# First attention of a fused two-layer network: one accumulator bank copied out by VectorE, and a PSUM bank of its own for single-bank fills

### Which function is being tuned?

```python
proj = x @ W_in.T + b_in
q, k, v = ...                     # 16 heads, 2048 tokens, 64 columns each
q, k = _rope(q, sin, cos), _rope(k, sin, cos)
att = jnp.einsum('bhqd,bhkd->bhqk', q, k) * scale
att = jnp.where(mask[None, None], att, -jnp.inf)      # causal
att = jax.nn.softmax(att, axis=-1)
y = jnp.einsum('bhqk,bhkd->bhqd', att, v)
return y.transpose(0, 2, 1, 3).reshape(b, t, H * VD) @ W_out.T + b_out
```

### What was edited?

The three two-bank slots now serve only rope, max and score fills, in banks 2 to 7. The fills v, turn, den and out share bank 0, and each of them waits until the one before it has been read. The sums over the values have only bank 1: after the last value product of a chunk VectorE copies the bank to SBUF (two buffers), the first value product of the next chunk waits for that copy, and the product with the reciprocal denominator reads the copy instead of PSUM.

```diff
--- before.py
+++ after.py
@@ -175,6 +175,7 @@
 LAG = 2
 DEN_LAG = LAG + 2
 OUT_LAG = LAG + 4
+SINGLES = ("v", "turn", "den", "out")
 PAIR_COLS = 4 * P
 
 
@@ -298,7 +299,8 @@
 def attention_a(nc, const, x, n, w_pairs, bias_pairs, value_bias, out_bias, trig, opening):
     plan = attention_schedule()
     fills = [s for s in plan if s[1]]
-    fill_no = {s: i for i, s in enumerate(fills)}
+    rings = {True: [s for s in fills if s[0] in SINGLES], False: [s for s in fills if s[0] not in SINGLES]}
+    fill_no = {s: i for ring in rings.values() for i, s in enumerate(ring)}
     scores = [s for s in plan if s[0] == "score"]
     score_no = {s[2:]: i for i, s in enumerate(scores)}
     after = Counts(plan).after
@@ -337,9 +339,10 @@
         zero = s.sb("zero", [P, 2])
         log_den = s.sb("log_den", [P, CW])
         rden = s.sb("rden", [P, CW])
+        y_sum = s.sb("value_sums", [P, 2, CW])
         yv = s.sb("attended", [P, 2, CW])
         ps = s.ps("slots_and_acc", [P, 8, CW])
-        acc_y = ps[:, 2 * SLOTS:8]
+        single, acc_y = ps[:, 0:1], ps[:, 1]
         ln = opening.layernorm(ps)
 
         loaded = s.sem("weights_loaded")
@@ -358,13 +361,17 @@
         value_done = s.sem("value_products")
         added = s.sem("den_added")
         rden_done = s.sem("rden_done")
+        y_copied = s.sem("value_sums_copied")
         y_done = s.sem("attended_done")
         prepared = s.sem("ones_and_zeros_prepared")
 
         rows_of = (slice(0, KD), slice(KD, P))
 
         def slot_of(step):
-            place = 2 * (fill_no[step] % SLOTS)
+
+            if step[0] in SINGLES:
+                return single
+            place = 2 + 2 * (fill_no[step] % SLOTS)
             return ps[:, place:place + 2]
 
         def probs_of(step):
@@ -434,14 +441,15 @@
                 for step in plan:
                     kind, p = step[0], step[2]
                     if step[1]:
-                        no = fill_no[step]
-                        if no >= SLOTS:
-                            old = fills[no - SLOTS]
+                        no, one = fill_no[step], step[0] in SINGLES
+                        back = 1 if one else SLOTS
+                        if no >= back:
+                            old = rings[one][no - back]
                             if old[1] == "dve":
                                 pe.wait_ge(dve_read, after("dve_read", old))
                             else:
                                 pe.wait_ge(act_read, after("act_read", old))
-                        if no == 2:
+                        if no == 1 and not one:
                             ln.wait(pe, NC - 1)
                         sl = slot_of(step)
                     if kind == "rope":
@@ -498,13 +506,13 @@
                     elif kind == "value":
                         c, kt = step[3:]
                         pe.wait_ge(act_read, after("act_read", ("score", "act", p, c, kt)))
-                        if kt == 0 and chunk_before(p, c, 2):
-                            pe.wait_ge(y_done, after("y_done", ("den", "act") + chunk_before(p, c, 2)))
+                        if kt == 0 and chunk_before(p, c, 1):
+                            pe.wait_ge(y_copied, NC * p + c)
                         if kt == 4 * c:
                             pe.wait_ge(dve_read, after("dve_read", ("v", "dve", p, c)))
                         a = first(c, kt)
                         for h in range(2):
-                            last = nc.tensor.matmul(acc_y[KD * h:KD * h + KD, c % 2, a:],
+                            last = nc.tensor.matmul(acc_y[KD * h:KD * h + KD, a:],
                                                     v[:, kt, KD * h:KD * h + KD], probs_of(step[2:])[:, h, a:],
                                                     start=(kt == 0), stop=(kt == 4 * c + 3))
                         last.then_inc(value_done, 1)
@@ -613,11 +621,17 @@
                 dve.wait_ge(out_loaded, 32)
                 for step in plan:
                     kind, p = step[0], step[2]
+                    if kind == "value" and step[4] == 4 * step[3] + 3:
+                        c = step[3]
+                        dve.wait_ge(value_done, after("value_done", step))
+                        if chunk_before(p, c, 2):
+                            dve.wait_ge(y_done, after("y_done", ("den", "act") + chunk_before(p, c, 2)))
+                        nc.vector.tensor_copy(y_sum[:, c % 2], acc_y).then_inc(y_copied, 1)
                     if kind == "den":
                         c = step[3]
                         dve.wait_ge(rden_done, after("y_done", step))
-                        dve.wait_ge(value_done, after("value_done", ("value", None, p, c, 4 * c + 3)))
-                        nc.vector.tensor_tensor(yv[:, c % 2], acc_y[:, c % 2], rden[:], ALU.mult).then_inc(y_done, 1)
+                        dve.wait_ge(y_copied, NC * p + c + 1)
+                        nc.vector.tensor_tensor(yv[:, c % 2], y_sum[:, c % 2], rden[:], ALU.mult).then_inc(y_done, 1)
                     if kind == "turned":
                         c = step[3]
                         dve.wait_ge(swapped, after("swapped", ("rope", "dve", p, c)))
```

### What did one profiled run look like?

The page is one execution under the profiler, slowest core; times in us unless marked ns, Lnnn a source line. Parts: engine busy times, 40 slices in busy tenths (PEclk is TensorE's granted clock), DMA queues, the critical chain, the costliest instruction groups (busy, mean ns, idle before and its releaser), DMA issues. The chain is left out here.

```text
span 2568.8 us, 34860 instructions
## 1 busy us (share of the span) xinstructions
PE 2313.2 (90%) x13619; PEld 871.5 (34%) x13619; DVE 1854.5 (72%) x1623; ACT 1611.9 (63%) x1968; POOL 1060.7 (41%) x420
## 2 busy tenths in 40 slices
PE   5999999999999998885899999999999999999788
PEld 2444444444444443442222222222222222222254
DVE  5564646465555550452899999999999999999666
ACT  2333343333333333444899999999999999997633
POOL 1676767677776765000133332323333232333200
PEclk7999999999999998997899999999999999999989
DMA  3010101000010101002101011110201111010000
GB/s 97 5 38 10 31 9 31 17 23 21 19 26 14 34 2 53 36 0 74 28 14 17 13 24 19 16 16 14 30 13 17 15 16 16 14 17 7 16 2 18
DMA packets 215602, 56.63 MB, mean 22 GB/s; under 512 B 197264, under 2 KB 209296, under 8 KB 215056
## 3 DMA queue, kind: packets, MB, share of 16 engines
q1 hardware_dynamic: 214576, 54.21, 10.6%
q10 hardware_dynamic: 864, 0.20, 0.0%
HBM read 29.05 MB, written 4.19 MB: 13 GB/s over the span
## 5 line engine op out<-in xcount | busy, mean ns | idle before, releaser
L912 POOL TENSOR_TENSOR hs_exps<-hs_exps,hs_r_total 128x2560 f32<-128x2560 f32 x64 | 361.7, 5651 | 838.1 <-ACT hs_r_total L1064 838.1
L563 ACT ACTIVATE aa_probs<-aa_slots_and_acc 128x1024 f32<-128x1024 f32 (+1 forms) x320 | 286.3, 895 | 516.6 <-PE aa_slots_and_acc L494 300.3
L591 POOL TENSOR_TENSOR aa_den<-aa_den,aa_probs 128x1024 f32<-128x1024 f32 (+3 forms) x264 | 532.9, 2019 | 98.0 <-ACT aa_probs L563 75.7
L1046 ACT ACTIVATE hs_rounded<-hs_slot 128x1024 bf16<-128x1024 f32 x512 | 488.2, 1070 | 17.1 <-PE hs_slot L969 17.0
L1054 ACT ACTIVATE hs_exps<-hs_slot 128x1024 f32<-128x1024 f32 x512 | 476.3, 1054 | 20.7 <-PE hs_slot L969 20.3
L1120 DVE TENSOR_TENSOR hs_exps<-hs_exps,hs_total 128x2048 f32<-128x2048 f32 (+1 forms) x192 | 393.5, 2104 | 26.2 <-ACT hs_total L1061 26.2
L658 DVE TENSOR_REDUCE aa_part_max<-aa_slots_and_acc 128x2 f32<-128x1024 f32 (+3 forms) x288 | 304.4, 1086 | 117.6 <-PE aa_slots_and_acc L469 74.7
L969 PE MATMUL hs_slot<-l1a_q_stack,l1a_k_tile 48*128 48x512 bf16 x2048 | 354.5, 388 | 21.5 <-DMA l1a_k_tile<-part_scratch 15.2
L961 PE MATMUL hs_slot<-hs_maxima,net_w_neg_ident_bf 128*128 128x512 bf16 x1024 | 287.5, 384 | 73.7 <-DVE hs_maxima L1100 73.7
L507 PE MATMUL aa_slots_and_acc<-aa_probs,aa_values 128*64 128x512 f32 (+3 forms) x1280 | 307.7, 560 | 0.0
L1108 DVE TENSOR_TENSOR hs_part_sums<-hs_exps 128x2048 f32<-128x2048 f32 x128 | 290.1, 2303 | 8.4 <-ACT hs_exps L1054 8.4
(11 more groups left out here) (238 smaller groups left out, 2418.5 us busy)
## 6 DMA issues: line engine op xcount, KB each, us to landing
aa_across_swapped<-aa_across SPq DMA_DIRECT2D x128, 128.0 KB, 2.3
l1a_k_tile<-part_scratch SPq DMA_DIRECT2D x756, 16.0 KB
l0b_w_ff_tw<-in_ff_tw SPq DMA_DIRECT2D x2, 2048.0 KB, 10.5
l1a_v_padded<-l1a_v_by_token SPq DMA_DIRECT2D x256, 16.0 KB, 2.0
part_scratch<-ph_parts SPq DMA_DIRECT2D x8, 384.0 KB, 3.4
l1a_q_stack<-part_scratch SPq DMA_DIRECT2D x48, 64.0 KB
first_w_trig<-in_trig SPq DMA_DIRECT2D x1, 2048.0 KB, 9.6
aa_weights<-in_aa_pairs SPq DMA_DIRECT2D x8, 192.0 KB, 2.3
```

What stands on the lines that cost most here:

```text
L563: nc.scalar.activation(probs_of(step[2:])[:, :, a:], sl[:, :, a:], ACT.Exp, scale=1.0 / 8.0).then_inc(act_read, 1)
L591: nc.gpsimd.tensor_tensor(dst, dst, src, ALU.add).then_inc(added, 1)
L912: nc.gpsimd.tensor_tensor(e, e, rtot[:, None, :].broadcast_to([P, POOL_HEADS, CW]), ALU.mult).then_inc(pool_scaled, 1)
L1046: nc.scalar.activation(rounded[:, g % 2, places(j)], slot[:, no % SLOTS], ACT.Copy).then_inc(read, 1)
```

### How fast was the old version?

| what | before |
|---|---|
| median of three runs | 2572.57 us (2572.11 to 2574.88) |
| the profiled execution's own time | 2570.66 us |
| span of its trace | 2568.8 us |
| busy in the span: TensorE matmul, VectorE, ScalarE, GpSimd | 2313.2, 1854.5, 1611.9, 1060.7 us |
| 135 us of the attention (335 to 470 us), same engines | 126.89, 74.90, 52.02, 94.91 us |
| granted TensorE clock in those 135 us | 0.99 |

### Faster or slower?

Run time stayed within half a per cent, up by 0.41%.

| | median | runs | ratio to before, 95% interval |
|---|---|---|---|
| before | 2573.73 us | 2572.11 to 2576.05, 4 runs | |
| changed | 2584.48 us | 2582.64 to 2585.21, 4 runs | 1.0041 (1.0028 to 1.0053) |

The change made the kernel 10.75 us slower, 0.41%.

What follows compares the result with a forecast made beforehand. The prediction took TensorE to bound the first attention. Waits relieved by 12 us, less 3 given back, less 2 for copies, made 7 us saved, near 2565.5 us, with a range from 2554 to 2576.

Steps and rivals of the forecast that it cites:

- TensorE bounds the attention, and only its idle time can shrink: First attention: TensorE is busy 126.89 of 135 us, no product is removed, so only about 8 us idle can shrink.
- Single-bank fills out of the ring give 12 us, less 3 given back: Two-bank fills run further ahead of VectorE, relieving about half of 24.3 us; earlier TensorE waits longer at turns, some 3 us.
- The 11.3 us of the turns: TensorE's waits at the turns in the attention: claimed to be for the maxima themselves, so 11.3 us stay.
- 32 copies add 22 us to VectorE and cost 2 us: Chunk ends: 0.69 us per copy, hidden at the shown boundary; late or delaying a maximum elsewhere, 2 us in all.
- The sum, 12 less 3 less 2: Whole kernel: 12 us from relieved waits, less 3 given back, less 2 for copies, is 7 us gained, near 2565.5.
- The strongest way to the other side: VectorE's queue sets waits, slots give nothing; copies cost 10 us, near 2582; chance of slower by over 0.2%: 0.15.

### Why was the prediction wrong?

**The main cause.** The time rose by 10.75 us, from 2573.73 to 2584.48 us, because the product of the sums with the reciprocal denominators came to read both operands from SBUF, where it waits for GpSimd. It took 0.69 us in all 32 cases while it read the sums from PSUM; reading their copy it took up to 2.42 us, 32.6 us in all against 22.1. Seventeen products start inside an addition of GpSimd and end 0.55 us after that addition; the others take 0.69 us. With the reciprocals moved to PSUM and nothing else, so that one operand comes from PSUM again, all 32 took 0.69 us and the kernel took 2564.3 us, 20.2 us less than the changed one and 10.3 us less than the kernel before beside it. In that kernel and in the one before, 17 products start inside an addition of GpSimd as well, and none is longer for it.

The Trainium skill's page "SBUF — State Buffer", section "SBUF: two separate sides", has the rule: VectorE and GpSimd share one port pair of SBUF, and a VectorE instruction with two SBUF inputs and a GpSimd instruction that reads SBUF exclude each other for whole instructions. The traces agree: with two SBUF inputs the product ends 0.55 us after GpSimd does, with one it takes 0.69 us across GpSimd's addition.

**How 10.5 us of longer products became 20.2 us.** The product is followed in VectorE's queue by reductions whose slots TensorE needs. At one place of every pair of heads TensorE waited 0.32 us before the change, about 1.2 us after it, and 0.60 us with the reciprocals in PSUM. Its listed waits in the attention were 56.3 us before, 64.1 in the changed kernel and 51.8 with the reciprocals in PSUM. The rest goes with the clock: between 60.5 and 1000 us it was granted at half (1.2 GHz) for 51.2 us in each of the three kernels with the long product and for 30.7 us in each of the three without it. With the reciprocals in PSUM TensorE's last product of the attention ended at 1007.3 instead of 1024.6 us: up to there TensorE was busy 924.4 instead of 931.6 us, for the same 6,128 products, and idle 10.5 us less. (These traces differ by 17.6 us in span and not by 20.2, as the second is of the slowest of its four runs, 2567.02 us.) That split is read from traces; no run held the clock and changed the waits alone.

VectorE's rotation sum, a part of the preparation that reads two SBUF tiles, waits for GpSimd in the same way. The 32 of them took 55.4 us before, 45.6 in the changed kernel and 51.7 with the reciprocals in PSUM, so the new order of slots had moved some of them away from GpSimd's additions. Rotation sums and products with two SBUF operands together took 55.4 us before, 78.3 in the changed kernel, 51.7 with the reciprocals in PSUM, and with all fills in one ring of three slots again 87.4 (reciprocals in SBUF) and 55.5 us (in PSUM). The times of the kernels, 2573.73, 2584.48, 2564.3, 2588.96 and 2572.13 us, go with these sums, but for the 0.1 us between the two near 55 us. How much of the gain below is due to the rotation sums was not tested.

**"TensorE bounds the attention, and only its idle time can shrink": half right.** It is the bound, and its waits are what moved. But its busy time was not fixed: it grew by 4.2 us with the same products, 5.2 us in the attention alone, as the clock fell more often there.

**"Single-bank fills out of the ring give 12 us, less 3 given back": right in sign, near in size, and the size by luck.** Against the kernel with all fills in one ring of three slots, the bank of its own gave 4.5 us with the long product (2588.96 to 2584.48 us) and 7.8 us without it (2572.13 to 2564.3 us), against 9 forecast. The path was another than argued. The waits of score blocks and scores for VectorE's maxima, and of the blocks for VectorE's reading of the projections, 24.3 us before, were to halve; without the long product they rose from 22.6 us (one ring) to 33.5 us (bank of its own). The 11.3 us of the turns (TensorE's transposes of the maxima) had been said to be waits for the maxima themselves that stay; they were waits for a slot and went away in all seven pairs. Most of it came back at the block behind, which waited 2.2 us where it had waited 0.86. VectorE was late there with a rotation sum that now met GpSimd, 2.19 to 2.25 us in the last six pairs, where it had taken 1.23.

**"32 copies add 22 us to VectorE and cost 2 us": right within the noise.** The copies took 0.69 us each, and none held up a value product. With the copy shrunk to one of its 512 columns the changed kernel took 2581.98 us, 2.5 us less. With copy and single accumulator but without the long product, and with all fills in one ring, the time stayed where it was: 2572.13 us, a ratio to the kernel before of 0.9993 (0.9984 to 1.0002).

**The step that failed.** The sum, 12 less 3 less 2, had no term for the product, whose other operand had moved. The change was priced by a pass of VectorE that reads PSUM, 0.69 us for each copy, and the line of the diff in which the product reads the copied sums got no price and no reason for that. The missing term was 17 to 20 us: that much went away when the reciprocals moved to PSUM, 2588.96 to 2572.13 us with all fills in one ring, 2584.48 to 2564.3 us with the bank of their own. Without it the forecast of 2565.5 us would have met the 2564.3 us of the kernel that has everything but that operand. The profile before did hold a sign: the rotation sum took 1.21 us at the shortest and 3.15 us at the longest, while GpSimd was busy 94.91 of 135 us.

**The strongest way to the other side** was named as copies that hold the next chunk's first product, 0.3 us at 32 ends, to 2582 us. The time came near it, but by another mechanism: no first value product waits for a copy in the trace, and the closest copy ends 0.31 us before the product that needs it.

### What carries over to other kernels?

When a change moves an operand of a VectorE instruction from PSUM to SBUF, look at what GpSimd does meanwhile: if the other operand is in SBUF too, the instruction can wait for the end of a GpSimd instruction that runs already, here for up to 1.7 us of the product, and the profile counts that as its busy time. Other instructions with two SBUF operands can come to meet GpSimd, or cease to, when the change shifts them in time. Compare the shortest and the longest time of instructions of one shape; a spread of 0.69 to 2.42 us is such a wait. Here one operand kept in a PSUM bank, whose next fill waits for the product anyway, turned a loss of 0.41% into a gain of 0.38%.

### What did the runs show of the hardware that had not been expected?

- A product of 128x512 with both operands in SBUF ended 0.55 us after GpSimd's instruction each time it met one, though it takes 0.69 us alone; the 128x1024 rotation sum, 1.21 us alone, ended 1.08 us after it.
- One product took 2.18 us and one 2.42 us, up to three and a half times its own length; the 15 others that met GpSimd took 1.09 to 1.27 us. GpSimd's next addition, which started while such a long product still ran, took 2.62 and 2.64 us in these two places, where the median of its shape is 2.38. The rotation sum holds GpSimd up too: an addition that started 0.05 us after one took 3.41 us.
- Time at half clock came in the same two amounts, 30.7 and 51.2 us between 60.5 and 1000 us, in three kernels each. After the attention it did not follow the time: 98.7, 90.4 and 103.7 us at half clock before, in the changed kernel and with the reciprocals in PSUM, in 1556.2, 1558.2 and 1557.8 us.
- In the second pair of the changed kernel the clock fell 2.2 us after TensorE had waited 1.2 us and, half a microsecond later, 0.64 us more; with the first of these waits at 0.60 us it did not fall there in any pair.
